# Layer normalisation with one number per token: variance and root in columns, spread back by ones and diagonals

### What does this kernel compute?

```python
def _layernorm(x, axis=-1, eps=1e-05):
    m = jnp.mean(x, axis=axis, keepdims=True)
    v = jnp.var(x, axis=axis, keepdims=True)
    return (x - m) / jnp.sqrt(v + eps)
...
x = x + _L0_xattn_ref(_layernorm(x, axis=-1), ctx_1024, ctx_1024, ...)
x = x + _L0_ffn_ref(_layernorm(x, axis=-1), ...)
x = x + _L1_xattn_ref(ctx_1024, ctx_1024, _layernorm(x, axis=-1), ...)
...
    # inside _L2_ffn_ref, in each of its DEPTH = 6 layers
    def ffn_layer(x, g, bln, W1, b1, W2, b2):
        mu = x.mean(-1, keepdims=True)
        var = ((x - mu) ** 2).mean(-1, keepdims=True)
        xn = (x - mu) / jnp.sqrt(var + 1e-05) * g + bln
```

### What was edited?

The old function stays, as `first_layer_norm`, for the two stages of L0. The other fourteen calls use a new `layer_norm`. The mean and the centring are as before. The variance is now taken with the squares as the stationary operand and one column of 1/128 as the moving one, so that each token's variance is one number: 128 tokens on the partitions, one column for each of the sixteen groups of tokens, 128x16 in all. The root and its Newton step run once on that 128x16 tile, after all four chunks. To bring the roots back along the features, the identity matrix is scaled by each of the sixteen columns (half on VectorE, half on ScalarE), and a matmul of a 128x128 matrix of ones with the diagonals puts them into PSUM. VectorE multiplies the centred chunk by them; gain and shift are one ScalarE operation per chunk. GpSimd only clears a tile where a caller asks for it.

```diff
+    def body(mean_ready, centred, squared, var_ready, offset, logs, y_ready, y_squared, v_scaled, halved, stepped, root_ready, spread_d, spread_a, root_spread, scaled, moved):
...
+            xc, sq, diag = (sb(n, [P, NCH, CH]) for n in ("xc", "sq", "diag"))
+            ve, ln, y, t, r = (sb(n, [P, NT]) for n in ("ve", "ln", "y", "t", "r"))
...
+            variance = C.ps[NCH][:, 0:NT]
+
+            @block.tensor
+            def _(pe):
+                for c in range(NCH):
+                    nc.tensor.matmul(C.ps[c][:, :], C.mean_w[:, :], src[:, cols(c)], start=True, stop=True).then_inc(mean_ready, 1)
+                for c in range(NCH):
+                    pe.wait_ge(squared, c + 1)
+                    for k in range(TPB):
+                        n = c * TPB + k
+                        mm = nc.tensor.matmul(variance[:, n:n + 1], sq[:, c, k * P:(k + 1) * P], C.mean_w[:, 0:1], start=True, stop=True, skip_group_check=True)
+                    mm.then_inc(var_ready, 1)
+                for c in range(NCH):
+                    pe.wait_ge(spread_d, c + 1)
+                    pe.wait_ge(spread_a, c + 1)
+                    nc.tensor.matmul(C.ps[c][:, :], C.ones[:, :], diag[:, c, :], start=True, stop=True).then_inc(root_spread, 1)
...
+                def root():
+                    dve.wait_ge(var_ready, NCH)
+                    nc.vector.tensor_scalar(ve[:, :], variance, LN_EPS, None, ALU.add).then_inc(offset, 1)
+                    dve.wait_ge(y_ready, 1)
+                    nc.vector.tensor_tensor(t[:, :], y[:, :], y[:, :], ALU.mult).then_inc(y_squared, 1)
...
+                    nc.vector.tensor_tensor(t[:, :], t[:, :], ve[:, :], ALU.mult).then_inc(v_scaled, 1)
...
+                    nc.vector.tensor_scalar(t[:, :], t[:, :], -0.5, 0.5, ALU.mult, ALU.add).then_inc(halved, 1)
...
+                    nc.vector.tensor_tensor(t[:, :], t[:, :], y[:, :], ALU.mult).then_inc(stepped, 1)
...
+                    nc.vector.tensor_tensor(r[:, :], t[:, :], y[:, :], ALU.add).then_inc(root_ready, 1)
+                    dve.wait_ge(root_ready, 1)
+                    for c in range(NCH):
+                        out = diag[:, c, 0:HB * P].rearrange("p (k e) -> p k e", k=HB)
+                        nc.vector.tensor_tensor(out, C.ident[:, :].unsqueeze(1).to_broadcast([P, HB, P]), r[:, c * TPB:c * TPB + HB].unsqueeze(2).to_broadcast([P, HB, P]), ALU.mult).then_inc(spread_d, 1)
...
+                root()
+                dve.wait_ge(centred, NCH)
+                for c in range(NCH):
+                    dve.wait_ge(root_spread, c + 1)
+                    out = HT[:, cols(c)] if gain is None else xc[:, c, :]
+                    nc.vector.tensor_tensor(out, xc[:, c, :], C.ps[c][:, :], ALU.mult).then_inc(scaled, 1)
...
+                act.wait_ge(offset, 1)
+                nc.scalar.activation(ln[:, :], ve[:, :], ACT.Ln).then_inc(logs, 1)
+                act.wait_ge(logs, 1)
+                nc.scalar.activation(y[:, :], ln[:, :], ACT.Exp, scale=-0.5).then_inc(y_ready, 1)
+                act.wait_ge(root_ready, 1)
+                for c in range(NCH):
+                    for k in range(HB, TPB):
+                        n = c * TPB + k
+                        copy = nc.scalar.activation(diag[:, c, k * P:(k + 1) * P], C.ident[:, :], ACT.Copy, scale=r[:, n:n + 1])
+                    copy.then_inc(spread_a, 1)
+                if gain is not None:
+                    for c in range(NCH):
+                        act.wait_ge(scaled, c + 1)
+                        nc.scalar.activation(HT[:, cols(c)], xc[:, c, :], ACT.Identity, scale=gain, bias=shift).then_inc(moved, 1)
...
 def l0_xattn(nc, C):
-    layer_norm(nc, C, C.HT)
+    first_layer_norm(nc, C, C.HT)
...
 def l0_ffn(nc, C):
-    layer_norm(nc, C, C.HT)
+    first_layer_norm(nc, C, C.HT)
```

More of the change, by code:

```diff
@@ L83, in _ @@
                 nc.vector.memset(C.eps[:, :], LN_EPS)
+                nc.vector.memset(C.ones[:, :], 1.0)
                 nc.vector.memset(C.one[:, :], 1.0)
@@ L89, in load_inputs, with first_layer_norm, body @@
     run_stage(nc, ["loaded", "turned", "kept"], body)
-def layer_norm(nc, C, HT, gain=None, shift=None, src=None, clear=None):
-    src = C.XT if src is None else src
-    def body(mean_ready, centred, squared, var_ready, logs, y_ready, root_ready, scaled, off_one, halved, corrected, added, normed):
+def first_layer_norm(nc, C, HT):
+    src = C.XT
+    def body(mean_ready, centred, squared, var_ready, logs, y_ready, root_ready, scaled, off_one, halved, corrected, normed):
         with ExitStack() as s:
@@ L131, in _ @@
                         dve.wait_ge(corrected, c + 1)
[L132 to L139, removed]
+                        nc.vector.tensor_tensor(HT[:, cols(c)], xc[:, c, :], tt[:, c, :], ALU.add).then_inc(normed, 1)
             @block.gpsimd
             def _(pool):
-                if clear is not None:
-                    nc.gpsimd.memset(clear, 0.0)
                 for c in range(NCH):
@@ L164, in _, with layer_norm @@
                         nc.scalar.activation(y2[:, c, :], y[:, c, :], ACT.Square).then_inc(root_ready, 1)
-    run_stage(nc, ["mean_ready", "centred", "squared", "var_ready", "logs", "y_ready", "root_ready", "scaled", "off_one", "halved", "corrected", "added", "normed"], body)
+    run_stage(nc, ["mean_ready", "centred", "squared", "var_ready", "logs", "y_ready", "root_ready", "scaled", "off_one", "halved", "corrected", "normed"], body)
+def layer_norm(nc, C, HT, gain=None, shift=None, src=None, clear=None):
+    src = C.XT if src is None else src
+    TPB = CH // P
+    HB = TPB // 2
+    def body(mean_ready, centred, squared, var_ready, offset, logs, y_ready, y_squared, v_scaled, halved, stepped, root_ready, spread_d, spread_a, root_spread, scaled, moved):
+        with ExitStack() as s:
+            sb = sbuf(nc, s)
+            xc, sq, diag = (sb(n, [P, NCH, CH]) for n in ("xc", "sq", "diag"))
+            ve, ln, y, t, r = (sb(n, [P, NT]) for n in ("ve", "ln", "y", "t", "r"))
+            block = s.enter_context(nc.Block())
+            cols = lambda c: slice(c * CH, (c + 1) * CH)
+            variance = C.ps[NCH][:, 0:NT]
[13 more added lines that the diff above has]
+                    nc.tensor.matmul(C.ps[c][:, :], C.ones[:, :], diag[:, c, :], start=True, stop=True).then_inc(root_spread, 1)
+            @block.vector
+            def _(dve):
+                def root():
[3 more added lines that the diff above has]
+                    nc.vector.tensor_tensor(t[:, :], y[:, :], y[:, :], ALU.mult).then_inc(y_squared, 1)
+                    dve.wait_ge(offset, 1)
+                    dve.wait_ge(y_squared, 1)
+                    nc.vector.tensor_tensor(t[:, :], t[:, :], ve[:, :], ALU.mult).then_inc(v_scaled, 1)
+                    dve.wait_ge(v_scaled, 1)
+                    nc.vector.tensor_scalar(t[:, :], t[:, :], -0.5, 0.5, ALU.mult, ALU.add).then_inc(halved, 1)
+                    dve.wait_ge(halved, 1)
+                    nc.vector.tensor_tensor(t[:, :], t[:, :], y[:, :], ALU.mult).then_inc(stepped, 1)
+                    dve.wait_ge(stepped, 1)
+                    nc.vector.tensor_tensor(r[:, :], t[:, :], y[:, :], ALU.add).then_inc(root_ready, 1)
[4 more added lines that the diff above has]
+                for c in range(NCH):
+                    dve.wait_ge(mean_ready, c + 1)
+                    nc.vector.tensor_tensor(xc[:, c, :], src[:, cols(c)], C.ps[c][:, :], ALU.subtract).then_inc(centred, 1)
+                root()
[4 more added lines that the diff above has]
+                    nc.vector.tensor_tensor(out, xc[:, c, :], C.ps[c][:, :], ALU.mult).then_inc(scaled, 1)
+            @block.scalar
+            def _(act):
+                nc.scalar.preload_act_table_set(LN_EXP)
+                for c in range(NCH):
+                    act.wait_ge(centred, c + 1)
+                    nc.scalar.activation(sq[:, c, :], xc[:, c, :], ACT.Square).then_inc(squared, 1)
+                act.wait_ge(offset, 1)
[3 more added lines that the diff above has]
+                act.wait_ge(root_ready, 1)
+                for c in range(NCH):
+                    for k in range(HB, TPB):
[3 more added lines that the diff above has]
+                if gain is not None:
+                    for c in range(NCH):
+                        act.wait_ge(scaled, c + 1)
+                        nc.scalar.activation(HT[:, cols(c)], xc[:, c, :], ACT.Identity, scale=gain, bias=shift).then_inc(moved, 1)
+            if clear is not None:
+                @block.gpsimd
+                def _(pool):
+                    nc.gpsimd.memset(clear, 0.0)
+    run_stage(nc, ["mean_ready", "centred", "squared", "var_ready", "offset", "logs", "y_ready", "y_squared", "v_scaled", "halved", "stepped", "root_ready", "spread_d", "spread_a", "root_spread", "scaled", "moved"], body)
@@ L2398, in program @@
         C.mean_w = sb("mean_w", [P, P])
+        C.ones = sb("ones", [P, P])
         C.eps = sb("eps", [P, 1])
```

### Where does the old version spend its time?

The page is one execution under the profiler, slowest core; times in us unless marked ns, Lnnn a source line. Parts: engine busy times, 40 slices in busy tenths (PEclk is TensorE's granted clock), DMA queues, the critical chain, the costliest instruction groups (busy, mean ns, idle before and its releaser), DMA issues. The chain is left out here.

```text
span 4448.6 us, 69783 instructions
## 1 busy us (share of the span) xinstructions
PE 3486.8 (78%) x22866; PEld 2187.6 (49%) x22866; DVE 2876.2 (65%) x8763; ACT 2219.0 (50%) x5080; POOL 1409.8 (32%) x1065
## 2 busy tenths in 40 slices
PE   4952782376899699979978997899699956955878
PEld 3740231132577367637754774577367622423455
DVE  4456658554887488668866885888588655555533
ACT  1013241233787388648855884787488622322412
POOL 0001010100665166436534661665266410010100
PEclk6555895677999899989999999999899977976889
DMA  0001400141000000000000000000000004103000
GB/s 21 0 5 48 52 10 5 37 47 31 9 5 5 27 4 5 4 27 5 4 22 8 4 4 24 7 5 5 27 4 5 4 10 67 17 7 73 17 29 10
DMA packets 132925, 77.59 MB, mean 17 GB/s; under 512 B 56010, under 2 KB 124632, under 8 KB 132572
## 3 DMA queue, kind: packets, MB, share of 16 engines
q1 hardware_dynamic: 132572, 73.21, 8.4%
HBM read 52.35 MB, written 13.64 MB: 15 GB/s over the span
## 5 line engine op out<-in xcount | busy, mean ns | idle before, releaser
L1644 PE MATMUL psum<-Wqkv,xs 128*128 128x512 f32 x1152 | 631.9, 636 | 93.6 <-DVE xs L1759 64.2
L1817 DVE CUSTOM_DVE_ANT_0 sml<-psum,win,nrq 128x160 f32<-128x160 f32 (+1 forms) x1536 | 471.5, 363 | 178.1 <-PE psum L1668 174.4
L1867 POOL TENSOR_TENSOR t<-qk,TB 128x512 f32<-128x512 f32 x384 | 566.1, 1494 | 57.0 <-ACT sqk L1894 57.0
L1946 ACT ACTIVATE el<-sml,nml 128x160 f32<-128x160 f32 (+1 forms) x1536 | 510.1, 408 | 52.7 <-DVE nml L1817 51.1
L1872 POOL TENSOR_TENSOR t<-t,t 128x1024 f32<-128x1024 f32 x192 | 458.2, 2386 | 20.8 <-DVE t L1769 6.1
L1072 ACT ACTIVATE PT<-psum 128x1024 f32<-128x1024 f32 (+1 forms) x256 | 245.4, 968 | 400.2 <-PE psum L915 215.8
L1875 POOL TENSOR_TENSOR t<-t,rt 128x512 f32<-128x512 f32 x192 | 203.7, 1061 | 655.5 <-DVE rt L1782 655.0
L1690 PEld LDWEIGHTS psum<-VV,pO 128*128 128x128 f32 x3072 | 379.2, 192 | 59.2 <-issue 37.3
L1690 PE MATMUL psum<-VV,pO 128*128 128x65 f32 x3072 | 389.0, 270 | 8.5 <-ACT pO L1961 6.2
L878 PE MATMUL psum<-KS,QS 48*128 48x256 bf16 (+2 forms) x1024 | 194.3, 304 | 195.5 <-DMA KS<-qk_parts 95.7
L147 POOL TENSOR_TENSOR xc<-xc,y 128x512 f32<-128x512 f32 x64 | 92.6, 1466 | 691.3 <-ACT y L161 677.4
(11 more groups left out here) (467 smaller groups left out, 6694.3 us busy)
## 6 DMA issues: line engine op xcount, KB each, us to landing
qk_parts<-parts SPq DMA_DIRECT2D x24, 512.0 KB, 2.6
QS<-qk_parts SPq DMA_DIRECT2D x384, 32.0 KB
KS<-qk_parts SPq DMA_DIRECT2D x384, 32.0 KB
Wqkv<-in_L_ffn_Wqkv_dram SPq DMA_DIRECT2D x18, 512.0 KB, 6.3
VP<-VV SPq DMA_DIRECT2D x192, 32.5 KB, 1.9
Wo<-in_L_ffn_Wo_dram SPq DMA_DIRECT2D x6, 512.0 KB, 7.6
mi<-in_mask_Bx1xSxS_ik_dram SPq DMA_DIRECT2D x1, 2048.0 KB, 8.7
WV<-in_L_ffn_expert_wv_dram SPq DMA_DIRECT2D x4, 512.0 KB, 5.5
```

The lines of the kernel that those rows point to most:

```text
L1644: nc.tensor.matmul(F[:, :], xs[:, u // 2 % 2, u % 2 * P:(u % 2 + 1) * P], Wqkv[:, w:w + CH], start=True, stop=True).then_inc(p_full, 1)
L1817: last = nc.vector.tensor_tensor_reduce(sm[:, c % 2, k, 0:W], SC[c % 2][:, hh, x * W:(x + 1) * W], win[:, u % 2, 0, KW - W:KW], nrq8[:, u ...
L1867: nc.gpsimd.tensor_tensor(t2[:, :, H, d * H2:(d + 1) * H2], qk[:, :, H, (1 - d) * H2:(2 - d) * H2], TB[:, u % 2, :, d * H2:(d + 1) * H2].u ...
L1946: last = nc.scalar.activation(e[:, c % 2, k, KW - W:KW], sm[:, c % 2, k, 0:W], ACT.Exp, scale=-1.0, bias=nm[:, c % 2, k:k + 1])
```

### What were the times without the change?

| what | value |
|---|---|
| time, median of 3 runs | 4451.96 us (4450.02 to 4459.2) |
| the profiled execution | 4450.45 us, span 4448.6 us |
| L107 mean matmuls (XS), one record of 512 columns | 865 ns mean |
| L110 variance matmuls, one record of 512 columns | 592 ns mean |
| L116 centring, 128x512 with a PSUM operand, VectorE | 687 ns |
| L154 square, 128x512, ScalarE | 630 ns |
| L129, L133 on VectorE | 981 and 945 ns mean, 677 ns the shortest L133 |
| L147 on GpSimd | 1466 ns mean |
| L2261, 128x16 on VectorE, each waiting for the one before | 186 ns |
| mean matmuls of one stage with a gain, first start | 3549.69 us |
| granted TensorE clock there | 0.50 up to 3554.00, 0.90 in 3554 to 3555, 1.00 from 3555 to 3564 |

### What was expected?

Each norm stage's chain between two barriers was taken as the bound. New stages of 13.7 us with a gain and 13.1 without gave 8 x 3.4 + 6 x 2.1 = 40 us less; forecast 4408 us, range 4382 to 4442.

### Did it help?

New time over old: 0.9904, so faster.

The kernel with the change took 4409.2 us (median of 4 runs, 4406.46 to 4411.85), the one before 4450.99 us (4 runs): ratio 0.9904, 95% interval 0.9887 to 0.9921. That is 42 us less, 0.96%, beside the 40 us of the prediction's sum. The parts of that sum came out otherwise, though.

What follows compares the result with a forecast made beforehand.

Steps and rivals of the forecast that it cites:

- the prediction's sum: Over the fourteen norm stages: eight with a gain 3.4 us shorter each, six without 2.1 us, 40 us less in all.
- the stages are on the path: Each norm stage stands between two barriers, so its chain, 17.1 us with a gain and 15.2 without, sets the time.
- the clock decides: The clock falls during the root; the four ones matmuls cost 3.6 us at full clock or 7 us at half.
- the spread at about 5.7 us: The four ones matmuls begin at half clock, which rises after some 4.4 us, and take about 5.7 us.
- small terms: In the new chain: variance 4.1 us, root 2.0, first diagonals 0.6, last multiply 0.7, gain on ScalarE 0.6.
- every stage without a gain taken at 15.2 us: Old chain without a gain, from first variance matmul to last VectorE operation: 15.2 us, used for all six such stages.
- A few more us in the next stage: A next stage that finds the clock already raised may give a few us more.
- The other side: Clock falls at once: variance 7.0 us, spread 7 us, stages 0.9 and 2.1 us longer, 4472 us; slower had chance 0.08.

### Why the prediction came out right, and where its steps failed

**The main cause.** The kernel gained 42 us (4450.99 to 4409.2) because the norm stages' own chain, from first variance matmul to last operation, fell from 245.5 to 205.0 us over the fourteen rewritten stages. The larger part is that GpSimd's products left the chain: the wide chain of before with these products on VectorE, in all norms, and nothing else changed, took 220.9 us in these stages and 4420.8 us in all, so this part is worth about 25 us. Some 11 us of it come from the twelve ordinary stages, 0.93 us each, and 13 us from two stages that GpSimd had held up.

The rest of the change adds the other 16 us (220.9 to 205.0): the narrow root with its spread, and the gain on ScalarE. The six stages without a gain became only 2.5 us shorter by it (88.4 to 85.9 us in sum), the eight with one 13.4 us (132.5 to 119.0). A gain made a stage of the wide chain 1.83 us longer (16.56 against 14.73 us), and the new chain's end behind the spread 0.85 us (1.57 against 0.72 us). An estimate from these figures puts about 8 of the 16 us on the gain's move to ScalarE; that move was not run alone. The split holds in this order of the two steps; the other order was not run. It rests on the stages of one profile each: the whole times, 4420.8 and 4409.2 us, have ratios to before whose intervals overlap (0.9901 to 0.9956 and 0.9887 to 0.9921).

**Right: the stages are on the path, and the clock decides.** The prediction had the clock fall while the root is worked out and the spread, the four matmuls that bring the roots back along the features, begin at half clock. It did: 1.00 until 3536.3, 0.50 at the spread's start at 3537.66, 1.00 again from 3543.1. The fall had been put 5.6 us behind the last wide matmul; the stage it was read from shows 5.4 us (3559.04 to 3564.4), and the new stage 4.8 us (3531.49 to 3536.3). With two unused wide matmuls between variance and spread the clock stayed at 1.00 in half of the stages, their spread took 3.7 instead of 6.4 us, and the whole took 4372.6 us. Avoiding the fall there, and a part of it elsewhere, was thus worth some 35 us (ratios to before of 0.9826 and 0.9904), nearly as much as the change gained.

**Failed: the spread at about 5.7 us.** The prediction let the clock rise 4.4 us after the spread's start, as one stage's mean matmuls had seen. It rose after 5.4 us in the stage shown, and the spread took 5.9 to 6.7 us, mean 6.4. The moment of rise read from one stage was taken for a constant; in the kernel before, the stretch from the first weight load of the mean to that of the variance took 3.1 to 6.1 us from stage to stage.

**Failed: small terms.** The sixteen variance matmuls took 3.6 us at full clock instead of the forecast 4.1; in four stages the clock was at 0.50 for a part of them, and they took about 1 us more. The root took 1.8 to 2.0 us, forecast 2.0. The first ones matmul began 0.9 us after the root; the forecast had 0.6 us for the first diagonals, a term that no row of before shows. The last multiply with the gain on ScalarE took 1.6 us, not 1.3. In the stage shown that makes 3.6 + 1.8 + 0.9 + 6.4 + 1.6 = 14.3 us, where 4.1 + 2.0 + 0.6 + 5.7 + 1.3 = 13.7 us had been forecast. A stage with a gain gave 2.6 us on the mean instead of 3.4, an ordinary one without 1.3 instead of 2.1.

**Failed: every stage without a gain taken at 15.2 us.** That came from one stage. Two of the six, the norms of L1's and L2's attention, took 20.5 and 22.4 us, because GpSimd began its first product 7 us after its clear, with a configuration instruction in between. With the clear moved behind the products this instruction came 6.8 and 8.7 us ahead of the first product, and the product started with the root. The two stages gave 5.7 and 8.8 us to the change instead of 2.1.

**Why the total still fits.** Eight stages with a gain gave 20.9 us instead of 8 x 3.4 = 27, four ordinary ones without gave 5.1 us instead of 8.4, and the two long ones 14.6 us instead of 4.2: 40.5 us against 40. The miss in the chain's terms and the overlooked wait cancel, and that is luck. The mean matmuls (3.1 us less) and the unchanged parts (4.8 us more) partly cancel too; why the latter moved was not settled.

**A few more us in the next stage** were forecast as possible, and are the step from the sum's 4412 to the 4408 us named. In four of the six layers of L2's block the stretch behind the norm became 0.6 to 0.7 us shorter, in the other two 0.5 and 0.7 us longer: no gain to speak of. In the stage shown the clock had risen at 3543.1 and fell again at 3546.5 (0.75 in that microsecond), just ahead of the next stage's first matmul at 3546.73. Where the two unused matmuls had kept it up into the next stage, in three layers, that stretch did become about 4 us shorter.

**The other side did not happen.** The prediction's way to a slower kernel had the clock fall at once, with the variance at 7.0 us and the spread at 7 us. In ten of the fourteen stages the clock held at 1.00 through the variance, and in the other four the variance took 4.5 to 4.8 us; the spread, at 6.4 us, stood about halfway between the 5.7 us forecast and this side.

### What carries over to other kernels?

A long wide chain made narrow can hand a part of its gain back to the clock: look at the granted clock where the next wide matmul will stand, and give TensorE wide work in the gap if it is free (here the spread took 6.37 us when it began at 0.50, and 3.67 us at 1.00). Before pricing a removed helper engine, list the length of every instance of the stage, since one typical instance hid two that were 5 and 7 us longer. An engine that shares the chain can cost both its waits and what it does to the other's operations: GpSimd cost this chain waits of up to 5.74 us in one stage, and beside its products two wide operations of VectorE took 2.36 us instead of 1.29.

### What did the runs show of the hardware that was not expected?

- In the stage shown the clock fell to 0.50 1.3 us after the end of the 32 one-column records of the variance, which had kept PE busy for 3.63 us. With two matmuls of 512 columns (1.96 us) behind such records, and an idle gap of 0.88 us after them, it stayed at 1.00 in seven stages; in four others it fell while these two matmuls ran.
- Beside a clear on GpSimd two `TENSOR_SCALAR` of VectorE with SBUF operands took 5.63 us instead of 0.75 us, and ended 0.6 us behind the clear. `TENSOR_TENSOR` with two SBUF operands took 2.36 us for two beside GpSimd's products, 1.29 us without them, and the operation with a PSUM operand kept its 1.29 us.
- Where GpSimd's configuration instruction stood between its clear and its first product, the idle time there was 6.97 and 6.90 us; the trace names only the configuration instruction there.
